# DLRM tower on one core: all ids in gapped runs, five one-hot slots, the last gram unit at the head of the next step, and another last block

## The chip, the cores and the metric

The kernel runs on 1 core of a Trainium2 chip. The metric is the device time of one execution in microseconds. Before the change the median of 3 runs is 390.68 us (390.53 to 391.47).

## What is computed

2048 samples carry 27 ids each. Every id picks a row of 128 numbers from its own table (125,000, 12,500, 1,250 or 1,000 rows). Of each sample's 27 rows all pairwise dot products are formed; the 351 products and 16 dense numbers go through a three-layer network. Everything is float32.

```python
e = jnp.stack([tbl_0[ids[:, 0]], ..., tbl_26[ids[:, 26]]], axis=1)   # 2048 x 27 x 128
xactions = jnp.einsum('bfd,bgd->bfg', e, e)
z = xactions[:, _TRIL_I, _TRIL_J]                                    # 2048 x 351
h = jnp.concatenate([z, dense_ctx], axis=1)
h = jnp.maximum(h @ W_top1 + b_top1, 0.0)                            # 367 -> 512
h = jnp.maximum(h @ W_top2 + b_top2, 0.0)                            # 512 -> 256
y = h @ W_top3                                                       # 256 -> 1
```

## The kernel before

The samples go in 8 blocks of 256, each in two halves of 128. There are no scheduler and no planner: each engine runs a list written out by hand (`first_step`, `step(b)` for b = 1 to 6, `last_step`, `last_layers`), and semaphores tie the lists together.

**Rows from the tables.** 16 of the 27 tables are gathered: GpSimd issues an indirect DMA for each table and half (32 per block, L392) into `emb`, which holds one block; a group of four waits until TensorE has turned the same group of the block before. TensorE turns each group of four (`turn`, L428) into a bank `p_turn`, and ScalarE copies it to `emb_t` (`copy_turned`, L629).

The 11 small tables (ten of 1000 rows, one of 1250) lie in SBUF, split in a high and a low float32r part (L614, L806). A row is picked by a product with a one-hot matrix. VectorE makes it (`make`, L800): one instruction compares the ids of two tables, 512 of them as uint16, with the row number of each of 125 partitions. Banks w = 0 to 4 hold two tables in 8 chunks each, bank 5 the large one in 10 chunks of 256 ids. So a block takes 50 one-hots. They lie in `ONEHOTS` slots in turn; VectorE waits until the product has used the slot, four one-hots ago. A chunk of banks 0 to 4 is four matmuls on TensorE (`pick`, L452), one of bank 5 two. In step b the picks are for block b + 1.

The ids of a bank lie in `ids_wide`, all 128 partitions alike, loaded by SP (`load_wide`). Their layout is `IDS`: a number of runs, their length, and spare ids at the end. Banks 0 to 2 are one run of 512. Banks 3 and 4 are three runs of 171 with a gap of one id between them (513 ids, the last one spare), bank 5 is three runs of 87. The compare reads such ids as a pattern of two dimensions and writes them as one.

**Dot products.** A block's pairwise products are four gram units (`grams(b, v)`, L467: 64 small products each; units 0 and 1 for the first half, 2 and 3 for the second). ScalarE copies a unit to `gram` in SBUF (`copy_gram`, L648), SP stores the whole block to DRAM when unit 3 is copied (`store_gram`, L317, and its wrapped part, L318), and loads it back as z with the pairs on partitions (`load_z`, L257, 12 loads, and two dense ones, L296). z is split in a high part (ScalarE, `high_of_z`, L660) and a low part (VectorE, `low_of_z`, L817).

**Layers.** In step b the three layers of block b - 1 run: layer 1 (L473) after all of z is split, its sums go through ScalarE and VectorE (`layer1_out`, `low_of_hid1`), layer 2 (L494), layer 3 (L510). VectorE copies y (`copy_y`, L828) between the ninth and the tenth one-hot of bank 5.

**The last block** has no picks beside it. `last_step` on TensorE: four turns, gram unit 0, two turns, unit 1, two turns, units 2 and 3, then the layers of block 6. ScalarE copies all eight turns. It also issues the last four z loads of block 6, behind copy_turned(7, 1, 0). high_of_z(6) stands behind copy_gram(7, 3). Then `last_layers`.

## Time and profile before

| | |
|---|---|
| median of 3 runs | 390.68 us |
| the profiled execution | 392.11 us, of which the span of the core is 390.3 |
| TensorE matmuls (PE) | busy 339.9 us, 87% of the span |
| TensorE weight loads (PEld), beside the matmuls | 321.4 us, 82% |
| VectorE (DVE) | 238.3 us, 61% |
| ScalarE (ACT) | 156.6 us, 40% |
| GpSimd (POOL) | 272.1 us, 70% |
| mean granted clock of TensorE, share of full speed | 0.958 |
| chain that ended last, by engine | PE 76%, DVE 8%, issue 5%, DMA 4%, ACT 3%, POOL 2%, SP's queue 1% |

The busy shares are means over three different parts: the start up to about 93 us (tables are loaded and split), six steps of about 41 us each, and the last block from 341 us on. What an edit is worth has to be read from the part in which it lies. "issue" is time in which an engine waited for nothing that the profile shows. In merged rows a number of equal instructions is written as x8, and the time beside it runs from the first one's start to the last one's end.

### The profile page before, as it was taken

Reading aid. Unit: us, or ns where it says so; the run is one execution under the profiler, and the core shown is the slowest. Engines: PE = TensorE matmul, PEld = TensorE weight load, DVE = VectorE, ACT = ScalarE, POOL = GpSimd, SP = SyncE. Lnnn points to the kernel's source line nnn. Section 1 sums busy time; section 2 is a strip of 40 time slices with the busy share of each in tenths; the row PEclk is TensorE's granted clock in tenths of the full one; section 3 lists DMA queues with packets and bytes.
Section 4 is the critical chain, followed back from the end, with each engine's and each line's share of the span. In section 5 each row is a group of like instructions: output and inputs, shape, how many; then the busy total and the mean of one; then the engine's idle time right before and its main releaser. Section 6 shows DMA issues by size and latency. Waiting matters only on the chain.

```text
span 390.3 us, 14063 instructions
## 1 busy us (share of the span) xinstructions
PE 339.9 (87%) x6290; PEld 321.4 (82%) x6290; DVE 238.3 (61%) x467; ACT 156.6 (40%) x266; POOL 272.1 (70%) x274
## 2 busy tenths in 40 slices
PE   0666897768999999999999999999989999975686
PEld 0666886658989899999999999999989999864676
DVE  4688587826964589638953895489655896200211
ACT  2451344312453235524453346334532355243524
POOL 6887757777777787777777777777777777771200
PEclk9997998996999999999999999999999999989688
DMA  6995243356433534244422632263325321341400
GB/s 171 245 244 126 63 132 109 105 148 207 114 74 71 181 89 113 59 145 132 113 61 72 212 107 64 71 203 94 91 66 188 90 56 54 126 145 34 163 14 1
DMA packets 33925, 44.39 MB, mean 114 GB/s; under 512 B 19051, under 2 KB 25832, under 8 KB 33866
## 3 DMA queue, kind: packets, MB, share of 16 engines
q1 hardware_dynamic: 24314, 25.95, 23.3%
q0 software_dynamic: 8512, 17.31, 16.6%
q8 instruction: 49, 0.80, 0.8%
q10 hardware_dynamic: 1040, 0.24, 0.3%
q14 instruction: 10, 0.08, 0.1%
HBM read 32.98 MB, written 10.49 MB: 111 GB/s over the span
## 4 chain that ended last, share of the span: by engine, by line
PE 76%; DVE 8%; issue 5%; DMA 4%; ACT 3%; POOL 2%; SPq 1%; ACTq 0%
PE p_pick L452 40%; PE p_gram L467 12%; PE p_mlp L473 8%; PE p_turn L428 6%; PE p_mlp L494 6%; DVE onehot L800 5%; DMA work<-in_tbl 4%; DVE parts L806 2%; PE p_mlp L510 2%; POOL emb L392 2%; PE p_turn L494 1%; PE p_pick L473 1%; DVE w_parts L811 1%; DMA emb<-in_tbl,idx 1%; ACT emb_t L623 1%
## 5 line engine op out<-in xcount | busy, mean ns | idle before, releaser
L392 POOL DMA_INDIRECT emb<-in_tbl,idx x262 | 268.8, 1026 | 82.9 <-issue 78.6
L800 DVE TENSOR_SCALAR onehot<-ids_wide,row_no 125x512 fp32r<-125x512 uint16 (+2 forms) x382 | 198.9, 579 | 76.6 <-PE p_pick L452 71.7
L452 PE MATMUL p_pick<-onehot,parts 125*128 125x256 f32 x1248 | 172.9, 296 | 24.7 <-DVE parts L806 19.3
L452 PEld LDWEIGHTS p_pick<-onehot,parts 125*128 125x128 f32 x1248 | 161.0, 199 | 27.6 <-issue 17.5
L623 ACT ACTIVATE emb_t<-p_pick 128x512 f32<-128x512 f32 (+1 forms) x46 | 39.8, 866 | 90.6 <-PE p_pick L452 90.6
L467 PE MATMUL p_gram<-emb_t 128*27 128x27 f32 x4096 | 56.0, 194 | 11.3 <-issue 4.9
L467 PEld LDWEIGHTS p_gram<-emb_t 128*27 128x27 f32 x4096 | 45.9, 104 | 22.7 <-issue 13.4
L629 ACT ACTIVATE emb_t<-p_turn 128x512 f32<-128x512 f32 x64 | 46.2, 729 | 38.1 <-PE p_turn L428 38.1
L428 PE MATMUL p_turn<-ident,emb 128*128 128x128 f32 x256 | 39.6, 280 | 1.8 <-DMA emb<-in_tbl,idx 1.4
L473 PE MATMUL p_mlp<-z_parts,w_parts 117*128 117x256 f32 (+2 forms) x252 | 35.0, 297 | 2.1 <-DVE z_parts L817 2.1
L648 ACT ACTIVATE work<-p_gram 128x432 f32<-128x432 f32 x32 | 17.0, 530 | 47.5 <-PE p_gram L467 47.5
L473 PEld LDWEIGHTS p_mlp<-z_parts,w_parts 117*128 117x128 f32 (+2 forms) x252 | 33.1, 203 | 2.2 <-DVE z_parts L817 2.2
L823 DVE TENSOR_TENSOR hid_parts<-work,hid_parts 128x256 fp32r<-128x256 f32 x32 | 13.8, 432 | 31.1 <-ACT hid_parts L672 31.1
L428 PEld LDWEIGHTS p_turn<-ident,emb 128*128 128x128 f32 x256 | 30.5, 144 | 2.8 <-DMA emb<-in_tbl,idx 1.6
L452 PE MATMUL p_pick<-onehot,large_parts 125*128 125x256 f32 x140 | 22.4, 301 | 3.9 <-DVE onehot L800 2.3
L494 PE MATMUL p_mlp<-hid_parts,w_parts 128*128 128x256 f32 x168 | 22.3, 286 | 2.4 <-DVE hid_parts L823 1.5
L494 PEld LDWEIGHTS p_mlp<-hid_parts,w_parts 128*128 128x128 f32 x168 | 20.6, 188 | 3.0 <-DVE hid_parts L823 1.7
L452 PEld LDWEIGHTS p_pick<-onehot,large_parts 125*128 125x128 f32 x140 | 18.5, 189 | 5.4 <-DVE onehot L800 2.5
L817 DVE TENSOR_TENSOR z_parts<-work,z_parts 117x256 fp32r<-117x256 f32 (+2 forms) x24 | 8.7, 417 | 21.0 <-ACT z_parts L660 21.0
L669 ACT ACTIVATE work<-p_mlp,b_sb 128x256 f32<-128x256 f32 x28 | 13.3, 474 | 7.4 <-PE p_mlp L473 6.8
L614 ACT ACTIVATE parts<-work 125x1024 fp32r<-125x1024 f32 x8 | 8.4, 1056 | 13.6 <-DMA work<-in_tbl 13.6
L672 ACT ACTIVATE hid_parts<-work 128x256 fp32r<-128x256 f32 x32 | 13.4, 418 | 1.0
(38 smaller groups left out, 86.4 us busy)
## 6 DMA issues: line engine op xcount, KB each, us to landing
gram_dram<-work SPq DMA_DIRECT2D x8, 864.0 KB, 3.6
work<-in_tbl SPq DMA_DIRECT2D x9, 480.0 KB
emb<-in_tbl,idx POOLq DMA_INDIRECT x262, 4.3
gram_dram<-work SPq DMA_DIRECT2D x8, 416.0 KB, 4.7
ids_wide<-in_ids_p SPq DMA_DIRECT2D x24, 128.2 KB
work<-gram_dram SPq DMA_DIRECT2D x84, 29.2 KB
ids_wide<-in_ids_p SPq DMA_DIRECT2D x15, 129.0 KB, 3.4
emb<-in_tbl SPq DMA_DIRECT2D x2, 480.0 KB
```

The costliest lines, as they stand in the source:

```text
L392: pool.indirect_dma_start(emb[:, h, slot], None, tables[f], bass.IndirectOffsetOnAxis(idx[:, b, h, at:at + 1], 0),).then_inc(landed, 16)
L428: last = pe.transpose(p_turn[r % 2][:, k * P:(k + 1) * P], emb[:, h, g * GROUP + k], ident[:])
L452: last = pe.matmul(p_pick[w % 2][:, cols], rows, onehot[:, hot, cols], start=c == 0 and part == 0 and n == tables_of(w)[0], stop=c == CHUN ...
L467: last = pe.matmul(p_gram[v % 2][32 * q:32 * q + F, k * F:(k + 1) * F], e, e, start=True, stop=True)
L473: last = pe.matmul(bank[:, 0:BLOCK], w1_parts[0:ZK[c], wp, c, n * P:(n + 1) * P], z_parts[0:ZK[c], zp, c], start=c == 0 and wp == zp == 0, ...
L494: last = pe.matmul(bank[:, 0:BLOCK], w2_parts[:, wp, n, m * P:(m + 1) * P], hid1_parts[:, hp, n], start=n == 0 and wp == hp == 0, stop=n = ...
L623: act.activation(embeddings(b % 2, NG + n[0], len(n), 0, BLOCK), p_pick[w % 2][:, 0:width(w)].rearrange("p (n s) -> p s n", s=BLOCK), ACT. ...
L629: act.activation(embeddings(b % 2, g * GROUP, GROUP, h * P, P), p_turn[turns_done(b, h, g) % 2][:].rearrange("p (k s) -> p s k", k=GROUP), ...
L648: act.activation(columns, p_gram[v % 2][:, 0:FILL * F].rearrange("p (k f) -> p f k", f=F), ACT.Copy).then_inc(gram_copied, 1)
L672: act.activation(hid1_parts[:, 0, n], hid[:, n % 2], ACT.Copy).then_inc(hid1_high, 1)
L800: dve.tensor_scalar(onehot[:, made % ONEHOTS, 0:runs * run], ids, row_no[0:ROWS, number:number + 1], None, ALU.is_equal)\
L823: dve.tensor_tensor(hid1_parts[:, 1, n], hid[:, n % 2], hid1_parts[:, 0, n].bitcast(f32), ALU.subtract).then_inc(hid1_split, 1)
```

## The change

1. **ids.** Banks 0 to 2 get the layout of banks 3 and 4: three runs of 171 with gaps. A compare then covers 513 ids. The banks of the last table take less room in `ids_wide`.
2. **slots.** Five one-hot slots instead of four.
3. **gram unit 3.** In steps 2 to 6 unit 3 of the block before is computed after the first four chunks of bank 0, and no longer ahead of bank 5 in its own step; step 6 has its own unit 3 there still. Its copy moves with it, and so does the store: SP issues store_gram(b - 1) at the head of step b, ahead of load_z(b - 1). All wide ids are asked for behind load_z. ScalarE copies turn(b, 1, 1) ahead of high_of_z.
4. **last block.** VectorE copies groups 1 and 3 of each half (`copy_odd`), ScalarE groups 0 and 2, with a semaphore `odd_copied`. ScalarE issues its z loads of block 6 behind copy_turned(7, 0, 2), and high_of_z(6) stands ahead of copy_gram(7, 2).

```diff
--- before.py
+++ after.py
@@ -36,11 +36,13 @@
 CHUNKS = [SMALL] * (PBANKS - 1) + [LARGE]
 FIRST = [SMALL * w for w in range(PBANKS)]
 STEPS = FIRST[-1] + LARGE
-ONEHOTS = 4
-
-
-IDS = [(1, 2 * BLOCK, 0)] * 3 + [(3, 171, 1)] * 2 + [(3, 87, 5)]
+ONEHOTS = 5
+
+
+IDS = [(3, 171, 1)] * 5 + [(3, 87, 5)]
 IDS_WIDE = 3 * (171 + 1)
+IDS_LAST = 3 * (87 + 1)
+IDS_ALL = (PBANKS - 1) * IDS_WIDE + IDS_LAST
 
 PBANKS_0 = 4
 STEPS_0 = SMALL * PBANKS_0
@@ -113,7 +115,7 @@
         emb_t = sb("emb_t", [P, BLOCK, ROWS_T], f32)
         parts = sb("parts", [ROWS, NS, 2, SMALL, D], f32r)
         large_parts = sb("large_parts", [ROWS, 2, LARGE, D], f32r)
-        ids_wide = sb("ids_wide", [P, PBANKS, IDS_WIDE], u16)
+        ids_wide = sb("ids_wide", [P, IDS_ALL], u16)
         row_int = sb("row_int", [P, SMALL + LARGE], i32)
         row_no = sb("row_no", [P, SMALL + LARGE], f32)
         onehot = sb("onehot", [ROWS, ONEHOTS, 2 * BLOCK + 1], f32r)
@@ -168,6 +170,7 @@
         picked_copied = sem("picked_copied")
         turned = sem("turned")
         turned_copied = sem("turned_copied")
+        odd_copied = sem("odd_copied")
         gram_done = sem("gram_done")
         gram_copied = sem("gram_copied")
         gram_stored = sem("gram_stored")
@@ -263,7 +266,7 @@
             def load_wide(b, w):
                 runs, run, _ = IDS[w]
                 n = runs * (run + 1)
-                sp.dma_start(ids_wide[:, w, 0:n], ids_p[b:b + 1, w, 0:n].broadcast_to([P, n]))\
+                sp.dma_start(ids_wide[:, w * IDS_WIDE:w * IDS_WIDE + n], ids_p[b:b + 1, w, 0:n].broadcast_to([P, n]))\
                     .then_inc(wide_in[w], 16)
 
             def load_piece(i):
@@ -352,14 +355,15 @@
                 load_weight(i)
 
             def step(b):
+                if 1 < b < LAST:
+                    store_gram(b - 1)
                 if b > 0:
                     load_z(b - 1)
                 if b + 2 < BLOCKS:
-                    for w in range(PBANKS - 1):
+                    for w in range(PBANKS):
                         wide_ahead(b + 2, w)
-                store_gram(b)
-                if b + 2 < BLOCKS:
-                    wide_ahead(b + 2, PBANKS - 1)
+                if b == 0 or b >= LAST - 1:
+                    store_gram(b)
 
             for b in range(BLOCKS):
                 step(b)
@@ -422,7 +426,14 @@
             def turn(b, h, g):
                 pe.wait_ge(gathered[h][g], (b + 1) * (16 * GROUP))
                 r = turns_done(b, h, g)
-                if r > 2:
+                if b == LAST and (h, g) >= (0, 2):
+
+                    before = h * GROUPS + g - 2
+                    if g % 2:
+                        pe.wait_ge(odd_copied, before // 2 + 1)
+                    else:
+                        pe.wait_ge(turned_copied, last_turn(LAST - 1, 1) + before // 2 + 1)
+                elif r > 2:
                     pe.wait_ge(turned_copied, r - 2)
                 for k in range(GROUP):
                     last = pe.transpose(p_turn[r % 2][:, k * P:(k + 1) * P], emb[:, h, g * GROUP + k], ident[:])
@@ -456,7 +467,11 @@
 
             def grams(b, v):
                 h, part = v // 2, v % 2
-                pe.wait_ge(turned_copied, last_turn(b, h))
+                if b == LAST:
+                    pe.wait_ge(turned_copied, last_turn(LAST - 1, 1) + (h + 1) * GROUPS // 2)
+                    pe.wait_ge(odd_copied, (h + 1) * GROUPS // 2)
+                else:
+                    pe.wait_ge(turned_copied, last_turn(b, h))
                 pe.wait_ge(picked_copied, banks_copied(b, last_bank(b)))
                 if units_done(b, v) > 2:
                     pe.wait_ge(gram_copied, units_done(b, v) - 2)
@@ -539,6 +554,8 @@
             def step(b):
                 turn(b, 0, 0)
                 pick(b + 1, 0, early)
+                if b > 1:
+                    grams(b - 1, 3)
                 turn(b, 0, 1)
                 pick(b + 1, 0, late)
                 turn(b, 0, 2)
@@ -560,7 +577,8 @@
                 pick(b + 1, 4, late)
                 grams(b, 2)
                 layer2(b - 1)
-                grams(b, 3)
+                if b == LAST - 1:
+                    grams(b, 3)
                 pick(b + 1, 5, ahead)
                 layer3(b - 1)
                 pick(b + 1, 5, rest)
@@ -722,6 +740,8 @@
 
             def step(b):
                 copy_turned(b, 0, 0)
+                if b > 1:
+                    copy_gram(b - 1, 3)
                 copy_turned(b, 0, 1)
                 copy_picked(b + 1, 0)
                 copy_turned(b, 0, 2)
@@ -729,8 +749,8 @@
                 copy_picked(b + 1, 1)
                 copy_picked(b + 1, 2)
                 copy_turned(b, 1, 0)
+                copy_turned(b, 1, 1)
                 high_of_z(b - 1)
-                copy_turned(b, 1, 1)
                 copy_gram(b, 0)
                 copy_picked(b + 1, 3)
                 layer1_out(b - 1, 0)
@@ -744,25 +764,24 @@
                 copy_gram(b, 2)
                 layer2_out(b - 1, 0)
                 layer2_out(b - 1, 1)
-                copy_gram(b, 3)
+                if b == LAST - 1:
+                    copy_gram(b, 3)
                 copy_picked(b + 1, 5)
 
             def last_step():
-                for g in range(GROUPS):
-                    copy_turned(LAST, 0, g)
-                copy_gram(LAST, 0)
-                copy_turned(LAST, 1, 0)
+                copy_turned(LAST, 0, 0)
+                copy_turned(LAST, 0, 2)
                 act.wait_ge(z_split, (LAST - 1) * ZCHUNKS)
                 act.wait_ge(gram_stored, LAST * 16)
                 act.wait_ge(wrap_stored, LAST * 16)
                 load_pairs(act, (LAST - 1) % 2, 2, z_in[2])
-                copy_turned(LAST, 1, 1)
+                copy_gram(LAST, 0)
+                copy_turned(LAST, 1, 0)
                 copy_gram(LAST, 1)
                 copy_turned(LAST, 1, 2)
-                copy_turned(LAST, 1, 3)
+                high_of_z(LAST - 1)
                 copy_gram(LAST, 2)
                 copy_gram(LAST, 3)
-                high_of_z(LAST - 1)
                 for n in range(N1):
                     layer1_out(LAST - 1, n)
 
@@ -796,7 +815,7 @@
                         dve.wait_ge(onehot_used, made - ONEHOTS)
                     number = c if CHUNKS[w] == SMALL else SMALL + c
                     runs, run, _ = IDS[w]
-                    ids = bass.AP(ids_wide, w * IDS_WIDE, [[PBANKS * IDS_WIDE, ROWS], [run + 1, runs], [1, run]])
+                    ids = bass.AP(ids_wide, w * IDS_WIDE, [[IDS_ALL, ROWS], [run + 1, runs], [1, run]])
                     dve.tensor_scalar(onehot[:, made % ONEHOTS, 0:runs * run], ids,
                                       row_no[0:ROWS, number:number + 1], None, ALU.is_equal)\
                         .then_inc(onehot_made, 1)
@@ -822,6 +841,12 @@
                     dve.wait_ge(hid1_high, b * N1 + (n + 1))
                     dve.tensor_tensor(hid1_parts[:, 1, n], hid[:, n % 2], hid1_parts[:, 0, n].bitcast(f32),
                                       ALU.subtract).then_inc(hid1_split, 1)
+
+            def copy_odd(h, g):
+                r = turns_done(LAST, h, g)
+                dve.wait_ge(turned, r)
+                dve.tensor_copy(embeddings(LAST % 2, g * GROUP, GROUP, h * P, P),
+                                p_turn[r % 2][:].rearrange("p (k s) -> p s k", k=GROUP)).then_inc(odd_copied, 1)
 
             def copy_y(b):
                 dve.wait_ge(y_done, b + 1)
@@ -870,6 +895,9 @@
                 make(b + 1, 5, range(LARGE - 1, LARGE))
 
             def last_step():
+                for h in range(HALVES):
+                    copy_odd(h, 1)
+                    copy_odd(h, 3)
                 low_of_z(LAST - 1)
                 low_of_hid1(LAST - 1)
                 copy_y(LAST - 1)
```

The line numbers in the rows of the changed kernel are its own (L463 is `pick`, L439 `turn`, L482 `grams`, L488, L509 and L525 the layers, L819 the one-hot, L848 `copy_odd`).

TensorE from the middle of one step to the head of the next (steps 2 and 3), before:

```order
L467 MATMUL p_gram<-emb_t 27x27 x64
L494 MATMUL p_mlp<-hid_parts,w_parts 128x256 x24
L467 MATMUL p_gram<-emb_t 27x27 x64
L452 MATMUL p_pick<-onehot,large_parts 128x256 x10
L510 MATMUL p_mlp<-w_sb,work 128x1 x4
L452 MATMUL p_pick<-onehot,large_parts 128x256 x10
L428 MATMUL p_turn<-ident,emb 128x128 x4
L452 MATMUL p_pick<-onehot,parts 128x256 x16
L428 MATMUL p_turn<-ident,emb 128x128 x4
```

The same place now:

```order
L482 MATMUL p_gram<-emb_t 27x27 x64
L509 MATMUL p_mlp<-hid_parts,w_parts 128x256 x24
L463 MATMUL p_pick<-onehot,large_parts 128x256 x10
L525 MATMUL p_mlp<-w_sb,work 128x1 x4
L463 MATMUL p_pick<-onehot,large_parts 128x256 x10
L439 MATMUL p_turn<-ident,emb 128x128 x4
L463 MATMUL p_pick<-onehot,parts 128x256 x16
L482 MATMUL p_gram<-emb_t 27x27 x64
L439 MATMUL p_turn<-ident,emb 128x128 x4
```

One gram unit has gone from behind layer 2 to behind the first four chunks of bank 0.

ScalarE in the last block, from its first turn copies to the first layer output, before:

```order
L629 ACTIVATE emb_t<-p_turn 128x128x4 x4
L648 ACTIVATE work<-p_gram 128x27x16
L629 ACTIVATE emb_t<-p_turn 128x128x4
L257 DMA work<-gram_dram 117x1x64 x4
L629 ACTIVATE emb_t<-p_turn 128x128x4
L648 ACTIVATE work<-p_gram 128x27x16
L629 ACTIVATE emb_t<-p_turn 128x128x4 x2
L648 ACTIVATE work<-p_gram 128x27x16 x2
L660 ACTIVATE z_parts<-work 117x256
L660 ACTIVATE z_parts<-work 122x256
L660 ACTIVATE z_parts<-work 128x256
L669 ACTIVATE work<-p_mlp,b_sb 128x256
```

And now:

```order
L647 ACTIVATE emb_t<-p_turn 128x128x4 x2
L260 DMA work<-gram_dram 117x1x64 x4
L666 ACTIVATE work<-p_gram 128x27x16
L647 ACTIVATE emb_t<-p_turn 128x128x4
L666 ACTIVATE work<-p_gram 128x27x16
L647 ACTIVATE emb_t<-p_turn 128x128x4
L678 ACTIVATE z_parts<-work 117x256
L678 ACTIVATE z_parts<-work 122x256
L678 ACTIVATE z_parts<-work 128x256
L666 ACTIVATE work<-p_gram 128x27x16 x2
L687 ACTIVATE work<-p_mlp,b_sb 128x256
```

Four turn copies are gone from ScalarE, its four z loads stand ahead of the first gram copy, and z is split ahead of the last two.

## Rows read from the trace of the kernel before

**Rows 1.** Windows: us, then busy us of PE, PEld, DVE, ACT, POOL, clock, DMA, GB/s.

```profile
217.17:258.40 41.23, 40.74 (x795) 39.02 (x794) 28.79 (x59) 17.98 (x32) 31.82 (x31) 1.00 0.38 111
```

**Rows 2.** Waits of PE, 134 to 341 us, all there are: total, times, longest.

```profile
PE p_mlp L494 <- issue: 1.0, 1, 1.0
```

**Rows 3.** Timeline of DVE, packed and gapped bursts: start, us, instruction.

```profile
55.37 3.34 DVE L800 TENSOR_SCALAR onehot<-ids_wide,row_no 125x512 fp32r<-125x512 uint16 x8
...
103.62 5.33 DVE L800 TENSOR_SCALAR onehot<-ids_wide,row_no 125x513 fp32r<-125x513 uint16 x8
```

**Rows 4.** Timeline of DVE: tenth one-hot of bank 5, then bank 0.

```profile
256.91 3.94 DVE L800 TENSOR_SCALAR onehot<-ids_wide,row_no 125x261 fp32r<-125x261 uint16 x9
```

**Rows 5.** Timeline of PE at the places of the walk.

```profile
89.40 3.75 PE L452 MATMUL p_pick<-onehot,parts 125*128 125x256 f32 x16 [1.78 <-DVE onehot L800]
...
107.14 0.60 PE L428 MATMUL p_turn<-ident,emb 128*128 128x128 f32 x4
...
258.15 2.15 PE L452 MATMUL p_pick<-onehot,parts 125*128 125x256 f32 x16
...
273.37 0.60 PE L428 MATMUL p_turn<-ident,emb 128*128 128x128 f32 x4
...
277.91 2.32 PE L473 MATMUL p_mlp<-z_parts,w_parts 117*128 117x256 f32 x18
...
294.88 1.69 PE L467 MATMUL p_gram<-emb_t 128*27 128x27 f32 x128
```

**Rows 6.** Timeline of DVE at the start.

```profile
24.13 1.71 DVE L800 TENSOR_SCALAR onehot<-ids_wide,row_no 125x512 fp32r<-125x512 uint16 x4
...
30.85 2.70 DVE L800 TENSOR_SCALAR onehot<-ids_wide,row_no 125x513 fp32r<-125x513 uint16 x4
```

**Rows 7.** Timeline of SP's queue, gram stores and z loads.

```profile
131.20 0.33 SPq L317 DMA_DIRECT2D gram_dram<-work  x1
...
136.18 6.54 SPq L257 DMA_DIRECT2D work<-gram_dram  x8
...
255.21 0.33 SPq L317 DMA_DIRECT2D gram_dram<-work  x1
...
258.81 6.81 SPq L257 DMA_DIRECT2D work<-gram_dram  x8
...
269.49 0.53 SPq L296 DMA_DIRECT2D work<-in_dense_t  x1
...
297.49 0.33 SPq L317 DMA_DIRECT2D gram_dram<-work  x1
```

**Rows 8.** DMA issues over the whole span: KB each, median us to landing.

```profile
work<-gram_dram POOLq DMA_DIRECT2D x4, 29.2 KB, 2.1
```

**Rows 9.** Timeline of all engines in the last block.

```profile
354.97 0.66 PE L428 MATMUL p_turn<-ident,emb 128*128 128x128 f32 x4 [1.35 <-DMA emb<-in_tbl,idx]
...
356.43 1.38 PE L467 MATMUL p_gram<-emb_t 128*27 128x27 f32 x135 [0.80 <-ACT emb_t L629]
...
359.94 1.21 PE L467 MATMUL p_gram<-emb_t 128*27 128x27 f32 x121 [2.13 <-issue]
...
363.21 6.69 PE L473 MATMUL p_mlp<-z_parts,w_parts 117*128 117x256 f32 x36 [2.07 <-DVE z_parts L817]
...
367.52 2.42 POOL L257 DMA_DIRECT2D work<-gram_dram  x4 [14.12 <-DMA gram_dram<-work]
```

**Rows 10.** Timeline of DVE and POOL at a z split.

```profile
233.92 1.09 DVE L817 TENSOR_TENSOR z_parts<-work,z_parts 117x256 fp32r<-117x256 f32 x3
...
234.02 1.80 POOL L392 DMA_INDIRECT emb<-in_tbl,idx  x1 [0.30 <-issue]
```

**Rows 11.** Windows in the last block, columns as in rows 1.

```profile
353.00:361.20 8.20, 3.86 (x265) 3.17 (x264) 0.00 (x0) 2.96 (x6) 0.41 (x1) 1.00 0.11 27
...
361.20:368.10 6.90, 4.88 (x23) 4.89 (x24) 1.52 (x4) 2.94 (x8) 0.58 (x1) 0.51 0.52 203
...
378.30:381.70 3.40, 3.40 (x18) 3.40 (x18) 0.00 (x0) 0.04 (x1) 0.00 (x0) 0.50 0.00 0
```

## The prediction

> **What bounds the kernel now.** I read the page first, then the stages, the waits, and TensorE and VectorE side by side over one step. In the step from 217.17 to 258.40 TensorE works 40.74 of 41.23 us [rows 1], and from 134 to 341 us nothing but a missing instruction holds it, once, for 1.0 us: no wait for VectorE, none for a gather [rows 2]. So in the steady steps TensorE sets the time, and VectorE (28.79 us busy) waits for it. GpSimd's gathers never stop, but only one wait in the whole trace is for them, 1.35 us before the last turn [rows 9]. At both ends it is otherwise: at the start one-hots and table splits stand on the path, in the last block the chain runs through copies, grams, z split and layers.
>
> **What the change costs a one-hot.** Eight packed 512-wide compares take 3.34 us and four 1.71, so one starts every 0.41 us (1.63 / 4) and takes 0.49; eight gapped ones take 5.33 and four 2.70, so one starts every 0.655 us and is ready 0.74 after its start [rows 3, 6]. The change makes 24 more per block gapped, those of banks 0 to 2: 24 x 0.24 = 5.9 us more VectorE time per step. Of 41.23 - 28.79 = 12.4 us idle this is free only if it falls into the idle time. It doesn't quite. The order on VectorE is nine one-hots of bank 5, copy_y (which waits for layer 3), the tenth, then bank 0: it can't run ahead, however many slots there are.
>
> The walk over one step, in the times of the step that begins at 256.5: the tenth one-hot of bank 5, released by copy_y, at 256.91, bank 0's first 0.4 later at 257.3 [rows 4]. With five slots none of the next 27 has to wait for a slot (TensorE has released the fifth before it by then, the tightest by some hundredths). The 28th, chunk 3 of bank 3, starts at 257.3 + 27 x 0.655 = 275.0 and is ready at 275.8; its matmuls take 0.5, so turn(b,1,1) stands at 276.3. Before, it stood at 273.37. The gram unit at the head takes 1.7 (the one of 294.88) from the tail [rows 5] of the step, so 273.37 + 1.7 = 275.1 would be no loss. The loss is 1.2 us per step, 1.17 with the third digits, for b = 2 to 6: **+5.85**. TensorE's need for the 28 is 258.15 to 273.37 plus 1.7, or 16.9 us, against 18.1 on VectorE: the head unit covers more than half of the hole, not all. Bounds: 0 if the first one-hot could start 1.2 earlier, 2.9 per step if the gram unit covered nothing. Behind this point VectorE has slack: its four last one-hots of bank 3 are made while grams(b,0) runs.
>
> Step 1 has no head unit, but TensorE enters it slowly (16 matmuls in 3.75 us against 2.15, rows 5), at 89.40, 0.04 after its first one-hot is ready, which so started at 88.8. Then 88.8 + 27 x 0.655 + 0.8 + 0.5 = 107.7 for turn(1,1,1), against 107.14 [rows 5]: **+0.6**.
>
> **The start.** Four packed one-hots between two splits took 1.71, four gapped 2.70 [rows 6]: +1.0 for a group on the path. Two groups, "early" of banks 1 and 2, lie so: 2 x 1.0. Of the groups "late" the fifth slot lets the first one-hot begin without a release, which gives back some 0.4 each time, twice: 1.2 us at the start of pick(0,3). Block 1's bank 0, again a group "late", gives back some 0.3. I take **+0.9**, between 0.5 and 2.0 (nothing given back). Later splits wait for tables that SP loads after the split before, and hide the slower one-hots of blocks 1's banks 1 and 2.
>
> **The gram unit and z.** store_gram now follows the head unit: its grams end at 262.3, 0.9 later the store is issued (from 296.57 to 297.49), the z loads begin 3.6 after it (255.21 to 258.81), the last of them starts 10.7 after the first (269.49) and lands some 2.1 later, as GpSimd's loads of this kind do [rows 5, 7, 8]: 279.5. Before, that was 271.6, with over 5 us to spare. The two halves of the split, some 0.4 each (three take 1.09, rows 10): 280.3. layer1 is due 4.54 after turn(b,1,1) (273.37 to 277.91), at 280.8. It fits by 0.5 us, and SP issues 12 loads there, one after another, with ScalarE waiting in high_of_z and VectorE in low_of_z; behind them only work that is due later. For steps in which a store lands late I put **+0.5** in all. One store took 5.0 until the loads began, not 3.6 (131.20 to 136.18): 1.4 later, less the 0.5, so bounds of 0 and 0.9 per step. Wide ids move behind z on SP's queue: needed a whole step later, nothing. Taking grams(b,3) out from between layer 2 and pick 5 leaves pick 5's first half, 1.5 us, ahead of layer 3, for the copy of layer 2's second sum.
>
> **The last block.** Before: the copy of turn(LAST,1,1) stands behind four z loads on ScalarE's queue; the last turn waits 1.35 for its gather to 354.97, copy, grams at 356.43, no instruction for 2.13, grams at 359.94, copy, z split, and layer1 at 363.21 after 2.07 of waiting [rows 9]. After: the loads are issued while grams(LAST,0) runs (from about 344), VectorE copies (1,1) at once, the gather is in, and turns (1,2) and (1,3) stand at 352.96 and 353.4. VectorE's copy of a turn has no row: between 0.49 (the packed compare) and 1.0, I take the gapped compare's 0.74, as wide. Grams at 354.85, **-1.6**. The z split is done by then: layer1 follows the grams directly, **-2.05**. The first four turns gain 0.1. Sum **-3.75**; the stall of 2.13 stays. Behind it gram_stored and wrap_stored are 1.6 earlier and ScalarE's loads, which wait for layer1_out, 3.75 earlier. GpSimd's loads after the wrap began at 367.52, now 365.9; ScalarE's then begin at about 366.8 at the earliest by the layers, so the layers still set it, and all 3.75 pass through.
>
> **GpSimd.** What packed one-hots hold back in the gathers goes. It buys only the 1.35 us counted above, since no other turn waits [rows 2, 9]. The Trainium skill says in "SBUF — State Buffer", section "Who interferes with whom", that a VectorE instruction with two SBUF inputs contends with a GpSimd one that reads SBUF, not with one that only writes. By that the z split would still hold a gather back if the gather reads; the gather that starts 0.1 us after the three subtractions of a z split took 1.80 us [rows 10], so the trace agrees. The sum is the same either way; only how long the gathers will be hangs on it.
>
> **Sum.** 0.9 + 0.6 + 5.85 + 0.5 - 3.75 = +4.1. The profiled execution took 392.11 (span 390.3), 1.4 above the median of 390.68; it would be 396.2, and the median 394.8 us.
>
> **Rivals.**
> A, the forecast, own range 392.5 to 397.5: 55%.
> B, the clock. In the last block the clock stood at half from 361.20 to 368.10, after a stretch in which TensorE worked 3.86 of 8.20 us [rows 11], and layer1 ran in it from 363.21. If it stays up, since that idle time shrinks by 3.6 us, layer1's 36 matmuls take twice the 2.25 or so of 18 (rows 5), not 6.7 us: -2.2, and if the stretch at 378.3 to 381.7 goes too, -1.7. Then 390.9, no change. Against it: the stalls and thin grams remain. 13%.
> C, the other side: VectorE keeps up. The mechanism is the head unit and the fifth slot as cover of the whole deficit; it decides if a one-hot starts every 0.61 us (0.655 - 1.2 / 27) or if bank 0's first starts 1.2 earlier. Then 5.85 and the 0.5 fall away: 390.68 + 1.5 - 3.75 = 388.4, faster. For it: VectorE idles 12.4 us per step. Against it: that idle time lies where all slots are full, in banks 4 and 5, and 0.655 holds in bursts of four and of eight, at 30 and at 103 us. 15%.
> D, z comes late: every store lands as the one of 131.20 did, and TensorE waits 0.9 for z in each of five steps instead of 0.5 in all: +4.0 more, 398.8. For it: a new time of day for store and loads, beside ids and gathers. Against it: the other stores shown took 3.6. 12%.
> That one-hots stay fast although gapped, rows 3 exclude. 5% is for what I don't see, a shifted instruction fetch (2.13 once, 1.0 once) above all, either way.
>
> **Numbers.** Faster by over 0.3% (1.2 us, about what a measurement here can tell): C and a part of the rest, 17%. Within 0.3%: B and the low edge of A, 13%. Slower: 70%. Range 388.2 to 399.0: it takes in C's time, A, B and D.
>
> **What would show it.** Of the changed kernel: VectorE's 32 gapped one-hots in one burst of about 21 us after copy_y without a wait for TensorE; TensorE waiting for one-hots, some 0.4 before the head unit and 0.8 in banks 2 and 3; steps of 42.4 us; even gathers with a long one beside the z split; last gathers landed some 10 us before their turns; z split that ends 0.5 us before layer1 needs them; layer1 of the last block right behind the grams. Wrong it is if steps stay at 41.2 (C), if TensorE waits for z_parts in the steps (D), or if the last layers run at full clock (B).

## The result, and the profile after

| | before | after |
|---|---|---|
| median | 390.94 us (390.53 to 391.47, 4 runs) | 400.1 us (396.24, 398.31, 401.89, 407.41) |
| the profiled execution | 392.11, span 390.3 | 396.24, span 394.1 |
| granted clock of TensorE in it | 0.958 | 0.974 |
| VectorE busy | 238.3 us | 280.1 us |
| GpSimd busy | 272.1 us | 257.0 us |

The change makes the kernel slower: the ratio of the comparable runs is 1.0163, 95% interval 1.0096 to 1.0229. In the run of 407.41 us the clock stood at 0.833 over the whole span, so the ratio leaves it out; the median of the other three is 398.31. The same kernel in a second set of executions gave a ratio of 1.0104 (0.9991 to 1.0218), so the loss is 1 to 1.6%, and only the first interval excludes that there is none. The forecast was 394.8 (388.2 to 399.0): the 398.31 lies inside the range by 0.7 us, the 400.1 of all four outside it. Its sign came out, and VectorE's pace as the main loss; its size was too small, and the profiled execution, forecast at 396.2, came out at 396.24 by luck, because two large errors cancel.

The page of the changed kernel, costliest groups of instructions (busy time, mean ns of one | idle time before them and what ended it):

```profile
L396 POOL DMA_INDIRECT emb<-in_tbl,idx x262 | 253.8, 969 | 94.4 <-issue 78.0
L819 DVE TENSOR_SCALAR onehot<-ids_wide,row_no 125x513 fp32r<-125x513 uint16 (+1 forms) x382 | 239.0, 692 | 45.1 <-PE p_pick L463 40.8
L482 PE MATMUL p_gram<-emb_t 128*27 128x27 f32 x4096 | 56.0, 195 | 12.5 <-issue 6.4
```

VectorE's one-hots now take 239.0 us in all (198.9 before). The gathers, which took 1026 ns each on average, take 969.

Step 2 on VectorE, from copy_y of step 1 to the split of z (timeline: start, us, instruction, idle time before it):

```profile
133.22 0.16 DVE L853 COPY y_sb<-p_mlp 128x2 f32<-128x2 f32 x1
133.30 6.37 DVE L819 TENSOR_SCALAR onehot<-ids_wide,row_no 125x261 fp32r<-125x261 uint16 x10
140.04 15.15 DVE L819 TENSOR_SCALAR onehot<-ids_wide,row_no 125x513 fp32r<-125x513 uint16 x23 [0.38 <-PE p_pick L463]
155.12 0.75 DVE L836 TENSOR_TENSOR z_parts<-work,z_parts 117x256 fp32r<-117x256 f32 x2
156.53 0.43 DVE L836 TENSOR_TENSOR z_parts<-work,z_parts 128x256 fp32r<-128x256 f32 x1 [0.67 <-ACT z_parts L678]
```

One tenth one-hot of bank 5 and 32 gapped ones stand in one burst behind copy_y, 23 of them in 15.15 us: 0.655 from start to start, as in [rows 3]. There is one wait in it, 0.38 us for a slot; of the VectorE waits in the next four steps at the same place three are of 0.37 to 0.46, and the one in step 4, where TensorE lacks an instruction, is of 1.89. TensorE beside it:

```profile
134.69 2.51 PE L463 MATMUL p_pick<-onehot,parts 125*128 125x256 f32 x16
137.13 1.82 PE L482 MATMUL p_gram<-emb_t 128*27 128x27 f32 x128
138.88 0.66 PE L439 MATMUL p_turn<-ident,emb 128*128 128x128 f32 x4
...
143.94 6.82 PE L463 MATMUL p_pick<-onehot,parts 125*128 125x256 f32 x48
...
153.21 0.60 PE L439 MATMUL p_turn<-ident,emb 128*128 128x128 f32 x4
...
201.10 2.43 PE L488 MATMUL p_mlp<-z_parts,w_parts 117*128 117x256 f32 x18 [0.79 <-DVE z_parts L836]
...
226.21 0.21 PE L482 MATMUL p_gram<-emb_t 128*27 128x27 f32 x2 [1.33 <-issue]
```

A group of 16 picks takes 2.51 where it took 2.15 [rows 5], and 48 take 6.82: between them TensorE waits for one-hots, each time too briefly to be printed. The turn of group 1 of the second half, turn(b,1,1), stands 19.99 us behind copy_y at 133.22. The two waits shown last are disturbances in later steps: z late, and an instruction missing inside the gram unit at the head.

To see where a step lost its time I cut each at that turn. The first part, from copy_y to turn(b,1,1), holds VectorE's burst; the second runs from there to the next copy_y. In the kernel before, the first part takes 16.70 to 16.74 us and the second 24.45 to 24.58, once 25.64 (0.96 of it a missing instruction). In the changed kernel, steps 2 to 6:

| | 2 | 3 | 4 | 5 | 6 |
|---|---|---|---|---|---|
| first part | 19.99 | 20.08 | 21.50 | 19.99 | 19.99 |
| second part | 22.54 | 23.36 | 23.68 | 22.99 | 24.70 |

The 24.70 of step 6 holds its own gram unit 3 besides.

TensorE's gram units themselves are slower in these steps. From the first matmul of a unit to what follows it, the 20 units of steps 2 to 6 take 35.6 us in the kernel before, 1.78 each; the 21 of the changed kernel take 40.1, 1.91 each, with one of 3.26 (the head unit of step 4) and several of 2.0 to 2.3.

The last block, TensorE of the changed kernel:

```profile
353.14 1.04 PE L439 MATMUL p_turn<-ident,emb 128*128 128x128 f32 x8
354.67 1.06 PE L439 MATMUL p_turn<-ident,emb 128*128 128x128 f32 x8 [0.49 <-ACT emb_t L647]
356.58 1.74 PE L482 MATMUL p_gram<-emb_t 128*27 128x27 f32 x128 [0.84 <-ACT emb_t L647]
358.25 1.09 PE L439 MATMUL p_turn<-ident,emb 128*128 128x128 f32 x8
...
361.68 1.09 PE L439 MATMUL p_turn<-ident,emb 128*128 128x128 f32 x8
363.62 0.25 PE L482 MATMUL p_gram<-emb_t 128*27 128x27 f32 x6 [0.84 <-ACT emb_t L647]
...
367.61 1.70 PE L482 MATMUL p_gram<-emb_t 128*27 128x27 f32 x123 [1.98 <-issue]
369.23 1.29 PE L488 MATMUL p_mlp<-z_parts,w_parts 117*128 117x256 f32 x5
```

Layer 1 begins when the last gram unit ends, there is no wait for a gather, and the stall ahead of unit 3 stayed (1.98, before 2.13 [rows 9]). The same block in windows (columns as in rows 1):

```profile
353.10:366.80 13.70, 9.51 (x423) 8.02 (x422) 3.90 (x7) 5.81 (x11) 0.00 (x0) 1.00 0.24 70
366.80:370.20 3.40, 2.60 (x127) 2.54 (x127) 0.00 (x0) 0.53 (x1) 0.00 (x0) 0.50 0.02 5
370.20:391.70 21.50, 17.15 (x133) 15.94 (x131) 4.57 (x12) 9.61 (x23) 2.42 (x4) 1.00 0.23 80
```

One stretch of 3.40 us is at half clock. The kernel before had three in its last block, those of [rows 11] and this one, beside its first gram units:

```profile
341.50:347.60 6.10, 4.21 (x125) 3.23 (x124) 0.00 (x0) 3.04 (x5) 4.58 (x6) 1.00 0.58 179
347.60:351.00 3.40, 3.34 (x74) 2.72 (x77) 0.00 (x0) 1.14 (x2) 2.70 (x3) 0.50 0.36 93
```

The balance of the two profiles, cut at copy_y (133.03 and 340.33 us before, 133.22 and 352.04 after; one gram unit of 1.74 us has left the first part for the second):

| part | forecast | measured | a second profile |
|---|---|---|---|
| start and step 1, without the unit | +1.5 | +1.9 | 0.0 |
| steps 2 to 6, without the unit | +6.35 | +9.8 | +10.5 |
| last block | -3.75 | -7.9 | -5.8 |
| sum | +4.1 | +3.8 | +4.8 |

The second profile is that of the changed kernel run again, below.

### The profile page after: what moved, and what is told of

Read it like the earlier page. It is cut to its first block, busy times and chain, and to the rows that moved or that the text cites. A ratio compares the mean times of both kernels' runs of the same rounds, so it can differ in the third digit from the quotient of the medians.

```text
span 394.1 us, 14067 instructions
## 1 busy us (share of the span) xinstructions
PE 345.4 (88%) x6290; PEld 320.8 (81%) x6290; DVE 280.1 (71%) x471; ACT 153.7 (39%) x262; POOL 257.0 (65%) x274
## 3 DMA queue, kind: packets, MB, share of 16 engines
q1 hardware_dynamic: 24314, 25.97, 22.9%
## 4 chain that ended last, share of the span: by engine, by line
PE 68%; DVE 8%; DMA 7%; SPq 6%; issue 5%; ACT 4%; ACTq 0%
PE p_pick L463 34%; PE p_gram L482 13%; PE p_mlp L488 8%; PE p_mlp L509 5%; PE p_turn L439 5%; SPq L260 5%; DVE onehot L819 5%; DMA work<-in_tbl 4%; DMA gram_dram<-work 2%; DVE parts L825 2%; PE p_mlp L525 2%; DMA work<-in_dense_t 1%; PE p_turn L509 1%; DVE w_parts L830 1%; ACT emb_t L647 1%
## 5 line engine op out<-in xcount | busy, mean ns | idle before, releaser
L396 POOL DMA_INDIRECT emb<-in_tbl,idx x262 | 253.8, 969 | 94.4 <-issue 78.0
L819 DVE TENSOR_SCALAR onehot<-ids_wide,row_no 125x513 fp32r<-125x513 uint16 (+1 forms) x382 | 239.0, 692 | 45.1 <-PE p_pick L463 40.8
L463 PE MATMUL p_pick<-onehot,parts 125*128 125x256 f32 x1248 | 183.7, 301 | 24.8 <-DVE parts L825 19.8
L463 PEld LDWEIGHTS p_pick<-onehot,parts 125*128 125x128 f32 x1248 | 164.5, 198 | 35.5 <-issue 16.6
L482 PE MATMUL p_gram<-emb_t 128*27 128x27 f32 x4096 | 56.0, 195 | 12.5 <-issue 6.4
L482 PEld LDWEIGHTS p_gram<-emb_t 128*27 128x27 f32 x4096 | 46.2, 106 | 23.3 <-issue 14.6
L647 ACT ACTIVATE emb_t<-p_turn 128x512 f32<-128x512 f32 x60 | 43.7, 731 | 34.1 <-PE p_turn L439 34.0
L439 PE MATMUL p_turn<-ident,emb 128*128 128x128 f32 x256 | 38.6, 276 | 0.5 <-ACT emb_t L647 0.5
L488 PE MATMUL p_mlp<-z_parts,w_parts 117*128 117x256 f32 (+2 forms) x252 | 33.8, 289 | 1.7 <-DVE z_parts L836 1.0
L488 PEld LDWEIGHTS p_mlp<-z_parts,w_parts 117*128 117x128 f32 (+2 forms) x252 | 31.5, 193 | 2.3 <-DVE z_parts L836 1.4
L439 PEld LDWEIGHTS p_turn<-ident,emb 128*128 128x128 f32 x256 | 29.5, 141 | 1.0 <-issue 0.7
L463 PE MATMUL p_pick<-onehot,large_parts 125*128 125x256 f32 x140 | 20.9, 294 | 3.6 <-DVE onehot L819 2.3
L509 PE MATMUL p_mlp<-hid_parts,w_parts 128*128 128x256 f32 x168 | 22.0, 286 | 1.5 <-DVE hid_parts L842 1.5
L509 PEld LDWEIGHTS p_mlp<-hid_parts,w_parts 128*128 128x128 f32 x168 | 20.5, 188 | 1.9 <-DVE hid_parts L842 1.7
L463 PEld LDWEIGHTS p_pick<-onehot,large_parts 125*128 125x128 f32 x140 | 18.2, 194 | 4.1 <-DVE onehot L819 2.5
L260 POOL DMA_DIRECT2D work<-gram_dram x4 | 2.4, 622 | 25.9 <-DMA gram_dram<-work 25.9
```

What stands on the lines that cost most here:

```text
L260: eng.dma_start(z[0:ZROWS, c, q * SPAN:(q + 1) * SPAN], pairs).then_inc(loaded, 16)
L396: pool.indirect_dma_start(emb[:, h, slot], None, tables[f], bass.IndirectOffsetOnAxis(idx[:, b, h, at:at + 1], 0),).then_inc(landed, 16)
L439: last = pe.transpose(p_turn[r % 2][:, k * P:(k + 1) * P], emb[:, h, g * GROUP + k], ident[:])
L463: last = pe.matmul(p_pick[w % 2][:, cols], rows, onehot[:, hot, cols], start=c == 0 and part == 0 and n == tables_of(w)[0], stop=c == CHUN ...
L482: last = pe.matmul(p_gram[v % 2][32 * q:32 * q + F, k * F:(k + 1) * F], e, e, start=True, stop=True)
L488: last = pe.matmul(bank[:, 0:BLOCK], w1_parts[0:ZK[c], wp, c, n * P:(n + 1) * P], z_parts[0:ZK[c], zp, c], start=c == 0 and wp == zp == 0, ...
```

## Experiments

Twelve kernels, one of them the changed kernel again, ran in three groups. Within a group all ran on one chip with the kernel before beside them, and each ratio is to that. The kernel before itself had medians of 393.12, 393.63 and 392.82 us there, with executions between 389.9 and 398.7: a spread of some two per cent that no single profile shows, so the intervals carry the verdicts and the profiles the places.

### Group 1: the parts of the change

**e_ids**: the kernel before, and only the ids gapped.

```diff
-IDS = [(1, 2 * BLOCK, 0)] * 3 + [(3, 171, 1)] * 2 + [(3, 87, 5)]
+IDS = [(3, 171, 1)] * 5 + [(3, 87, 5)]
```

> The kernel before with only the ids of banks 0 to 2 gapped; four slots, gram unit 3 and the last block as before. Theory 1, VectorE's pace: without the gram unit ahead of it TensorE waits 2.9 us for one-hots in each of steps 2 to 6, 1 in step 1 and 1.5 at the start, against 1.35 for the gather that is no longer late: 390.9 + 14.5 + 2.5 - 1.35 = about 406.5. Theory 2, the shorter gathers pay for it: under 395.

Measured 411.31 us, ratio 1.0467 (1.0403 to 1.0531). First part of a step 19.70 us, five times within 0.02, against 16.7; the copy_y of step 1 at 139.95 against 133.03. So 3.0 us per step, and 6.9 at the start. Without a gram unit or more slots as cover VectorE sets the first part, as the walk said. The start is the surprise: four slots and gapped ids cost 6.9 us there. Of the two theories the first holds, with 5 us more than its 406.5.

**e_flat**: the changed kernel with banks 0 to 2 packed again.

```diff
-IDS = [(3, 171, 1)] * 5 + [(3, 87, 5)]
+IDS = [(1, 2 * BLOCK, 0)] * 3 + [(3, 171, 1)] * 2 + [(3, 87, 5)]
```

> The changed kernel with the ids of banks 0 to 2 packed again; five slots, the gram unit at the head and the last block stay. Theory 1, VectorE's pace costs the steps: without the gapped one-hots TensorE waits for none in the steps, which fall to about 41.3 us, but layer1 is due 1.2 us earlier than in the changed kernel while the z loads are not, so each of five steps waits some 0.7 us for z: 390.9 - 2.2 - 1.6 + 3.5 = about 391, spread over several us. Theory 2, z is not late there: 387. Theory 3, the pace is not the cause of the longer steps: 396 or more.

Measured 391.58 us, ratio 0.9946 (0.9906 to 0.9985). The first part takes 18.5 us, which is the old 16.7 and the unit (19.59 once, with a missing instruction of 0.87). The second takes 22.9 to 23.4 in three steps, 27.05 in step 4, and 25.63 in step 6, which holds its own unit. The two largest waits of TensorE between 134 and 355 us:

```profile
PE p_mlp L488 <- DVE z_parts L836: 2.5, 1, 2.5
PE p_gram L482 <- issue: 2.0, 5, 0.9
```

With packed ids TensorE came to layer 1 earlier than z did in one of five steps, by 2.5 us, and 3.4 us at half clock follow that wait (240.9 to 244.3). That is rival D's mechanism, once. The gram units count for more: the 21 in the steps take 42.3 us, 5.6 above 1.75 each. Against the changed kernel's 1.0163 the gapping of banks 0 to 2 is thus what makes it slower: with them packed the same kernel is at 0.9946, and the intervals don't touch.

**e_end**: the kernel before with the new last block alone (its `last_step` lists, `copy_odd`, the waits on `odd_copied`).

> The kernel before with only the new last block (VectorE copies half the turns, z split ahead, ScalarE's z loads earlier); ids, slots and gram units as before. Theory 1, the last block saves by its own edits: the z split gives 2.05 us, the first turns 0.1, but packed one-hots still hold the gathers back, so the last turn still waits for its gather (1.35) and the 1.6 are not to be had: 388.7 us. If the clock in the last block also stays up, as in the changed kernel: 385. Theory 2, the gain of the last block in the changed kernel came from the earlier gathers: 390 or more here.

Measured 391.61 us, ratio 0.9967 (0.9924 to 1.001): no difference that the runs can tell. Steps as before. From copy_y of step 6 to the end 48.5 us against 50.0: the order's gain ahead of layer 1 is there (19.65 from the first turn to layer 1 against 21.74), although unit 0 takes 5.50 in a half-clock stretch from 347.7 to 354.6. But the next such stretch, 361.4 to 368.2, now covers layer 1 from its start at 361.3, and from there to copy_y it takes 14.76 against 12.96. Up to 388 us TensorE is at half clock for 13.6 us of the last block, as before. So the 7.9 us of the changed kernel are not the new order alone.

**e_zroom**: the changed kernel with gram unit 1, and its copy on ScalarE, ahead of layer 1, to give z 1.8 us more room. Of the diff, TensorE's part:

```diff
                 pick(b + 1, 3, late)
+                grams(b, 1)
                 layer1(b - 1, range(0, 2))
                 turn(b, 1, 2)
                 layer1(b - 1, range(2, N1))
-                grams(b, 1)
```

> The changed kernel with gram unit 1 computed ahead of layer1 in each step instead of behind it, so that z has 1.75 us more before layer1 needs it; the work is the same. Theory 1, the z loads arrive within half a microsecond of their need, and what makes the changed kernel's executions differ (396.2 to 401.9) is how late they are: no wait for z in the steps, a median of 395 to 396, and a spread under 2 us, as the kernel before has. Theory 2, the spread comes from the clock or from instruction fetches: as wide as before, median 398.

Measured 408.9 us (402.57 to 411.85), ratio 1.0441 (1.0347 to 1.0534), slower than the changed kernel, where 395 to 396 was expected. No wait for z is left in its trace, but other ones came: 3.3 us for instructions in gram units, and copies of hidden sums that VectorE does later hold up bank 4's one-hots. The rows for this, TensorE in step 4 (the last one's 16 picks take 2.17 in the changed kernel):

```profile
244.05 1.54 PE L482 MATMUL p_gram<-emb_t 128*27 128x27 f32 x117
247.07 0.29 PE L482 MATMUL p_gram<-emb_t 128*27 128x27 f32 x11 [1.47 <-issue]
247.29 3.90 PE L488 MATMUL p_mlp<-z_parts,w_parts 117*128 117x256 f32 x18
...
255.93 2.71 PE L463 MATMUL p_pick<-onehot,parts 125*128 125x256 f32 x16
```

So late z is not all that spreads the steps; the experiment moved too much to price it.

### Group 2: the changed kernel again, its neighbours, and a better one

**e_after2**: the changed kernel once more.

> The changed kernel once more, beside the others of this group. Theory W (the walk through VectorE plus stalls that it can't absorb): 396 to 402 us, about 1.6% above the kernel before, with steps of 42.5 us where nothing stalls and of 43.4 to 45.2 where an instruction is missing inside VectorE's burst or z is late; which steps are the long ones may differ from the first profile. Last block again 42 us from the sixth copy_y to the end, with at most one stretch of 3.4 us at half clock. Rival: the long steps have a fixed place (z late by the order on SP's queue), and the same steps (b = 2 to 4) are long by the same amounts.

Measured 398.77 us (396.2 to 402.39), ratio 1.0104 (0.9991 to 1.0218). The steps, from one copy_y to the next, take 43.9, 42.78, 44.66, 43.64 and 44.59 (with the extra unit), against 42.53, 43.44, 45.18, 42.98 and 44.69. The first part is again 19.95 to 19.99, and in step 4 21.22; step 4 has its missing instruction in the head unit both times (1.33 and 0.99 us), while z was late in step 3 the first time (0.79) and in step 2 the second (1.19). So one disturbance has a fixed place (e_flat and e_zroom have it in step 4 too) and the other wanders. The 21 gram units take 41.3 us here, 40.1 there. The last block took 44.2 us, not 42: its half-clock stretch was 6.8 us long, not 3.4 as I expected.

**e_nohead**: the changed kernel with gram unit 3, its copy, the store and ScalarE's split of z where they stood before. Of the diff, TensorE's part:

```diff
                 pick(b + 1, 0, early)
-                if b > 1:
-                    grams(b - 1, 3)
...
-                if b == LAST - 1:
-                    grams(b, 3)
+                grams(b, 3)
```

> All ids gapped, five slots, the new last block, but gram unit 3 and its store where they stood before. Theory W: the gram unit no longer covers 1.7 us of VectorE's deficit, so each of the steps 2 to 6 is 1.7 us longer than the 42.5 of an undisturbed step, 44.2; z is in time, so the spread above that is small: 403 to 406 in all, 1 to 2% above the changed kernel. Rival (the late store costs as much as the gram unit covers): the same as the changed kernel, 397 to 401.

Measured 401.86 us, ratio 1.0215 (1.0134 to 1.0296), 0.8% above e_after2 where theory W wanted 1 to 2%, and the intervals of the two overlap, so the runs do not separate them. Profile: the five steps sum to 219.0 us, those of the changed kernel without the extra unit to 217.1 and 217.8. The gram unit at the head, which should have covered 1.74 us five times, gives back 1.1 to 1.9 us in all. The parts say why. VectorE makes its 33 one-hots in one burst, with no wait for a slot:

```profile
222.10 0.16 DVE L846 COPY y_sb<-p_mlp 128x2 f32<-128x2 f32 x1
222.18 21.42 DVE L812 TENSOR_SCALAR onehot<-ids_wide,row_no 125x261 fp32r<-125x261 uint16 x33
```

The first part is 19.52, so with the unit inside it (19.99) the unit costs 0.47 there and not nothing: 2.4 in five steps. z is in time in every step, where the changed kernel waits 1.0 and 1.2 us for it. And the 20 gram units take 34.6 us; those of the changed kernel, without the one extra, take 3.7 and 4.9 us more in the two profiles. All five kernels with the unit at the head (after, e_after2, e_flat, e_zroom, e_head2) have this: 3.0 to 5.6 us above 1.75 a unit in the steps. Of the nine others eight have -0.6 to 1.0, and e_best 2.2. The gaps of over 0.1 us inside them end by "issue"; what makes the units slower no run shows. So of 8.7 us (five units of 1.74) the place of the unit loses 2.4 in the first parts, some 4 to 5 in gram units and 1.0 to 1.2 to z.

**e_slots**: the kernel before with five slots (and the closer layout of `ids_wide` that makes room for them).

```diff
-ONEHOTS = 4
+ONEHOTS = 5
```

> The kernel before with five one-hot slots and nothing else. Theory W: the fifth slot lets a burst of one-hots begin before a slot is released, which at the start, where one-hots are on the path, gives 2.9 us; the steady steps wait for nothing and stay at 41.2 us: 387.5 to 388.5, 0.7% faster. Rival (slots are worth nothing, the earlier copy_y of the kernel with packed ids came from the splits): 390.5 to 391, no change.

Measured 389.94 us, ratio 0.9877 (0.9804 to 0.995): faster, by 1.2% where 0.7% was expected. The copy_y of step 1 stands at 131.26 (1.8 earlier), and three of five steps take 40.6 to 40.7 instead of 41.2, which I had not expected: in those the second part is 24.0 to 24.1, not 24.5. In the profile all of 4.3 us is gained by 336.02, the copy_y of step 6, and then lost again. TensorE in the last block:

```profile
344.88 0.66 PE L430 MATMUL p_turn<-ident,emb 128*128 128x128 f32 x4 [1.27 <-DMA emb<-in_tbl,idx]
...
349.34 0.66 PE L430 MATMUL p_turn<-ident,emb 128*128 128x128 f32 x4 [0.21 <-DMA emb<-in_tbl,idx]
354.24 1.11 PE L430 MATMUL p_turn<-ident,emb 128*128 128x128 f32 x4 [4.25 <-DMA emb<-in_tbl,idx]
```

The last turn stands at 354.24, against 354.97 in the kernel before [rows 9], although TensorE came 4.3 us earlier. Here is a second bound: GpSimd. Besides, TensorE is at half clock for 17 us from 350.0, in this wait and behind it. The profiled execution, 392.01, is the slowest of four (the fastest 388.56), and over all of them the slots do gain: the profile shows where a gain can be lost, not that it always is. (The two profiles are of different chips; of their spans, 390.1 and 390.3, I take the places of the waits, and of the ratio the gain.)

**e_best**: packed ids, five slots, gram unit in its old place, new last block. Its diff to the changed kernel is e_nohead's and e_flat's together.

> Packed ids in banks 0 to 2, five slots, the new last block; gram unit 3, its copy, its store and ScalarE's high_of_z stand where they stood before. Theory W: steps of 41.2 to 41.5 us as before, since both things that lengthen them are gone (the gapped one-hots, and the store that came late before the z loads); start 2.9 us shorter by the fifth slot; last block 3 to 8 us shorter by its order and, if the clock stays up, by that: 381 to 387, 1 to 2.5% faster than before. Rival (the gram unit at the head of the step is what saves time, the slots nothing): no gain over the kernel with only the new last block, 391.

Measured 389.49 us (385.59 to 390.09), ratio 0.9846 (0.9758 to 0.9934), the best ratio of all, though within the interval of e_slots and of e_mix1 below. The time lies above the 381 to 387 that I expected, the ratio within the 1 to 2.5%. Steps are as expected, 41.2 to 41.6; the five are 2.2 us longer than those of e_slots, and the 20 gram units in them take 37.2 us against 34.4. The two kernels have the same lists up to there, so this is a difference between executions. From copy_y of step 6 to the end it takes 51.8 us, longer than before: TensorE waits 0.69 and 3.95 us for gathers, and 17 us are at half clock. GpSimd there:

```profile
349.92 0.94 POOL L395 DMA_INDIRECT emb<-in_tbl,idx  x1 [0.30 <-issue]
351.16 0.94 POOL L395 DMA_INDIRECT emb<-in_tbl,idx  x1 [0.30 <-issue]
```

Its last gather starts at 351.16, in e_slots at 351.74, and in the kernel before at 352.46: with packed ids GpSimd goes from gather to gather without a pause that TensorE causes, and ends there however fast TensorE is (e_flat, also without a pause, at 349.35).

### Group 3: how much is to be gapped, and the unit four chunks later

**e_mix1, e_mix2, e_mix0**: e_best with some of banks 0 to 2 gapped.

```diff
-IDS = [(1, 2 * BLOCK, 0)] * 3 + [(3, 171, 1)] * 2 + [(3, 87, 5)]
+IDS = [(1, 2 * BLOCK, 0)] * 2 + [(3, 171, 1)] * 3 + [(3, 87, 5)]                       # e_mix1
+IDS = [(1, 2 * BLOCK, 0)] * 1 + [(3, 171, 1)] * 4 + [(3, 87, 5)]                       # e_mix2
+IDS = [(3, 171, 1)] + [(1, 2 * BLOCK, 0)] * 2 + [(3, 171, 1)] * 2 + [(3, 87, 5)]       # e_mix0
```

> Packed ids, five slots and the new last block, but bank 2 gapped and banks 0 and 1 packed. Theory G (GpSimd's gathers are the second bound: with all of banks 0 to 2 packed the last gather starts at 351 to 352.5 us however fast TensorE is, 15 us later than it needs; a gapped bank takes 5 us off that): VectorE has 3 us of slack in a step before TensorE waits for it (16.60 us from copy_y to the turn of group 1 of the second half with packed ids, 19.52 with three gapped banks, 5.9 us more on VectorE), one bank costs 1.96, so steps stay within 0.2 us of the 41.2 to 41.6 with packed ids; the last gather starts at 346 to 347; the wait of 3.95 us in the last block goes, and with it most of the 17 us at half clock: 382 to 385 against 389.5, 1 to 1.5% faster. Rival (the wait in the last block has nothing to do with the one-hots): last gather at 351, 389 to 390.

> As before it, but banks 1 and 2 gapped and only bank 0 packed. Theory G: 3.9 us more on VectorE in a step against 3 of slack: head of the step 17.4 to 17.8 us, steps 42.0 to 42.4, so 4 us lost in five steps against the kernel with one gapped bank; the gathers, 10 us early, have nothing left to give: 386 to 389. Rival (the more gapped, the faster, since the gathers gain 5 us a bank): under 383.

> As the first, but bank 0 is the gapped one, and banks 1 and 2 packed. Theory G: what counts is the sum of VectorE's time up to the last one-hot that TensorE needs, so long as slots are full before a gapped bank; ahead of bank 0 they are not, since VectorE comes from copy_y with nothing made ahead. So TensorE waits 4 x 0.13 us or so in each half of bank 0 and can't get it back: steps 0.5 to 1.0 us longer than with bank 2 gapped, 385 to 389. Rival (only the sum counts): the same time as with bank 2 gapped.

| | banks gapped of 0 to 2 | first part, us | mean gather, ns | last gather | median, us | ratio |
|---|---|---|---|---|---|---|
| e_best | none | 16.6 | 1030 | 351.16 | 389.49 | 0.9846 (0.9758 to 0.9934) |
| e_mix1 | 2 | 17.17 | 1020 | 352.56 | 388.0 | 0.9875 (0.9822 to 0.9929) |
| e_mix0 | 0 | 17.25 | 1039 | 353.61 | 392.17 | 0.998 (0.9943 to 1.0018) |
| e_mix2 | 1, 2 | 17.74 | 991 | 346.62 | 392.61 | 0.9979 (0.9941 to 1.0016) |
| e_nohead | 0, 1, 2 | 19.52 | 976 | 351.18 (held back by turns) | 401.86 | 1.0215 (1.0134 to 1.0296) |

The medians of e_mix1, e_mix2 and e_mix0 all lie above what I expected (382 to 385, 386 to 389, 385 to 389).

Theory G's wall is there, but not the price that I gave it. A gapped bank 2 takes 2.6 us off the gathers (10 ns of 262), not 5, and a gapped bank 0 adds to them; the 1020 lies inside the 1017 to 1032 ns by which kernels with packed banks differ among themselves, and the 1039 is 7 above. Two banks take most of the gain. That packed one-hots are what slows a gather can be read from single ones: in the kernel before the 63 gathers that run beside packed one-hots alone take 1.09 us on average, the 83 beside gapped ones alone 0.94, and none of these more than 0.95. Besides, one-hots that are slower at the start delay TensorE's first turns and so the whole chain: GpSimd waits 4.31 us for a turn at 56.16 in e_mix1, and not at all there in e_best. So e_mix1's wait of 3.6 us in the last block stayed, against my expectation, in its one profile, which is of the slowest of its six executions (391.39, the fastest 385.39). The first part gets 0.6 us longer for one bank and 1.1 for two, then 1.8 more for the third. Which bank is gapped hardly matters for the first part (17.17 and 17.25), but the runs do tell the two apart: e_mix0 is 4 us slower than e_mix1, and the intervals don't touch. In the profiles the copy_y of step 1 stands 2.4 us later in e_mix0 and the five steps are 0.9 longer, which is not the 0.5 to 1.0 a step that I expected; the cause of the whole difference stays open. The profile of e_mix2 shows a last block with the gathers in. Its profiled execution took 388.04 us, and TensorE's last block waits for no gather:

```profile
344.09 1.04 PE L438 MATMUL p_turn<-ident,emb 128*128 128x128 f32 x8
345.61 1.07 PE L438 MATMUL p_turn<-ident,emb 128*128 128x128 f32 x8 [0.48 <-ACT emb_t L643]
347.51 1.76 PE L481 MATMUL p_gram<-emb_t 128*27 128x27 f32 x128 [0.84 <-ACT emb_t L643]
349.21 1.09 PE L438 MATMUL p_turn<-ident,emb 128*128 128x128 f32 x8
```

But its other nine executions took 388.8 to 395.6, and the ratio of 0.9979 says that it is no faster than the kernel before. The profile is of the fastest of the ten: what differs in the others isn't in any trace.

**e_head2**: the changed kernel with TensorE's gram unit behind all eight chunks of bank 0, and ScalarE's copy of it behind copy_turned(b, 0, 1). TensorE's part:

```diff
-                if b > 1:
-                    grams(b - 1, 3)
                 turn(b, 0, 1)
                 pick(b + 1, 0, late)
+                if b > 1:
+                    grams(b - 1, 3)
```

> The changed kernel with TensorE's gram unit behind all eight chunks of bank 0, four chunks later. The changed kernel takes 19.99 us from copy_y to the turn of group 1 of the second half, where the forecast's walk gave 19.6; VectorE's slots fill up while TensorE computes the unit (0.38 us of waiting at 140.04). Theory S (slots): four chunks later VectorE has less of a lead, no slot wait is left, and the head takes 19.5 to 19.7, 0.3 to 0.5 less per step; the store is 2.4 us later and TensorE waits 1 to 2.4 us for z in most steps: 400 to 406 in all. Rival (the 0.4 is from elsewhere): head 19.99 as now.

Measured 414.41 us, ratio 1.0485 (1.0404 to 1.0565). The first part is 20.0 to 20.3, no shorter, so theory S falls as I wrote it. But VectorE's timeline shows the wait for a slot again, just later:

```profile
320.47 8.99 DVE L819 TENSOR_SCALAR onehot<-ids_wide,row_no 125x261 fp32r<-125x261 uint16 x14
329.89 12.53 DVE L819 TENSOR_SCALAR onehot<-ids_wide,row_no 125x513 fp32r<-125x513 uint16 x19 [0.43 <-PE p_pick L463]
```

It follows the unit. While TensorE is busy with the unit and the turn behind it (1.77 and 0.36 us) VectorE makes three one-hots ahead, and all five slots are full; from then on the burst is 0.4 us late. In the other four steps the wait is 0.37 to 0.64. VectorE had no less lead at the second place; that TensorE waits for every chunk there and never lets it grow is my reading, as those waits are too brief to print. Most of the rest of the loss is z: TensorE waits 1.69, 2.87, 4.75, 0.83 and 1.90 us for its split, 12.0 in all, for a store that goes out 2.6 us later (9.5 us behind copy_y, 6.95 in the changed kernel). Three of these waits, those of 2.87, 4.75 and 1.90, are each followed or overlapped by a stretch at half clock (205.8 to 209.2, 253.6 to 260.4, 349.2 to 352.6), in steps that have none in the kernel before. I had expected 1 to 2.4 a step and 400 to 406 us; z slips by more than its store. So the changed kernel's order leaves z next to no room, as the forecast had it with 0.5 us.

### What the last block's first gram unit tells

The experiments together bear on where the part of the last block that I had not forecast came from. Unit 0 of the last block, from its first matmul to the next turn, beside the start of GpSimd's last gather, from the timelines of all 14 profiles:

| | unit 0 starts | last gather starts | unit 0 takes | first turn to layer 1 |
|---|---|---|---|---|
| before | 344.99 | 352.46 | 3.58 | 21.74 |
| e_slots | 340.66 | 351.74 | 2.30 | 26.30 |
| e_end | 345.11 | 349.00 | 5.50 | 19.65 |
| e_best | 340.81 | 351.16 | 3.79 | 23.27 |
| e_mix1 | 342.81 | 352.56 | 3.01 | 22.70 |
| e_mix0 | 346.10 | 353.61 | 4.95 | 20.06 |
| e_flat | 348.83 | 349.35 | 2.66 | 17.34 |
| e_mix2 | 347.51 | 346.62 | 1.70 | 16.44 |
| after | 356.58 | 348.83 | 1.67 | 16.09 |
| e_after2 | 355.41 | 347.51 | 1.48 | 15.90 |
| e_nohead | 357.72 | 351.18 | 1.40 | 15.83 |
| e_zroom | 359.59 | 351.37 | 1.68 | 16.90 |
| e_ids | 365.91 | 358.48 | 1.56 | 21.18 |
| e_head2 | 373.19 | 362.55 | 1.52 | 16.32 |

Where gathers were still being issued it took 2.3 to 5.5 us, in most with missing instructions or half clock in it; where they were over, 1.4 to 1.7. Half clock alone is not the reason: in e_slots, e_mix1 and e_flat unit 0 ran at full clock and took 2.30, 3.01 and 2.66. There is no exception in this place, and e_ids shows it with the old order of the last block. But that gathers are the cause is not shown, and two things speak against gathers alone. In the steps of the kernel before, where gathers run all the time, each of the 20 gram units takes 1.6 to 2.0 us ([rows 5] has one of 1.69). And unit 1 of the changed kernel's last block takes 2.41, from 359.27, with no gather left. No run took the gathers away by themselves. That they end early in the changed kernel is the other face of what makes it slow: TensorE comes 12 us later.

## Why the forecast was right or wrong

**The walk: right in kind, one link wrong.** A gapped one-hot every 0.655 us, one burst of 32 behind copy_y, and TensorE waiting for one-hots: all as written [rows 3, 4]. e_ids and e_nohead show it with the unit in its old place. The turn that the walk puts 19.64 behind copy_y stands at 19.52 in e_nohead, where no unit is at the head. The link that failed is "none of the next 27 has to wait for a slot". I had checked the slots against TensorE's pace in the kernel before and put the unit in without asking what VectorE does during it. It fills the slots and stops for 0.34 to 0.46 us, so the first part is 19.99: 0.35 us in each of five steps, +1.8 (and 1.2 to 1.5 more once, where an instruction of the unit came late and the slots stood full still longer). With six slots the wait should go; no run tried it.

**The term of 5.85 + 0.5 was too small by 3.4 us.** It measured 9.8, and 10.5 in the second profile. The first parts sum to 101.55, 3.35 above five times 19.64; the second ones are 0.5 above the steps before without the unit, where I gave 0.5 for late z. In the second profile it is 2.9 and 1.7. The steps before hold a missing instruction that cost 1.1; without it the second parts are 1.7 and 2.8 above. z explains 1.0 and 1.2 of that. Slower gram units are the rest, a term that I had put at nothing. The missing instruction in the unit at the head, 1.33 and 0.99 us in step 4 of both, I had put among the unforeseen 5%. Each lengthened its first part by 0.2 us more than its own length (1.5 and 1.2). So did the one of 0.96 in the kernel before (1.1), where TensorE is the bound: neither kernel wins such a stall back.

**The start: the sum was near, its terms weren't.** I had 2.0 for gapped groups, 1.1 back for the slots and 0.6 for step 1. The experiments have 6.9 for the ids with four slots, and the fifth slot gives most of it back (the copy_y of step 1 at 139.95 in e_ids, and at 134.21 in e_nohead with five slots). They are some 2.6 and 5 times what I took. One start is a rough measure, though: the changed kernel, its second profile and e_head2 have the same lists up to there, and their copy_y stands at 133.22, 131.30 and 132.38. That the sum came near is luck in the same degree; by the second profile it is 0.0 where I had 1.5.

**z: the margin of 0.5 us was about right, and too thin.** In step 2 the last part of the split ends at 156.96, 0.8 before layer 1 at 157.76; in step 3 TensorE waits 0.79, in step 4 0.23. In the second profile TensorE waits 1.19 once. Rival D (5 x 0.9) did not happen in the changed kernel. e_flat waits once, for 2.5, and only e_head2, whose store is later still, waits in all five steps.

**The last block: the term of -3.75 was mis-sized by 4.1.** From the first turn to turn(1,2): before 11.49, after 8.54, -2.95 where I had -0.1; of this 1.9 is unit 0, which no longer runs into the half clock at 347.6 and has no gathers beside it, and which of the two counts is not shown. From there to the last units' grams: 3.47 to 1.94, -1.53 where I had -1.6. To layer 1: 6.78 to 5.61, -1.17 where I had -2.05. Behind it: -0.75 and -1.42 for the two blocks' layers, together -2.2 of the 3.9 that rival B had. In the second profile the first of these is lost again to a half-clock stretch of 6.8 us (14.51 from layer 1 to copy_y against 12.21 and, before, 12.96). So B's mechanism came, beside A. I had put them as rivals, and they were no alternatives: one is a loss in the steps, the other a gain behind them. VectorE's copy of a turn takes 0.70 to 0.71 us, taken as 0.74.

**Rival C fell.** The head unit and the fifth slot do not let VectorE keep up. The gram unit's place buys 1.1 to 1.9 us of the 8.7 that it saves if nothing else moves.

**GpSimd.** As forecast the gathers are even, with a long one beside the z split:

```profile
153.92 0.94 POOL L396 DMA_INDIRECT emb<-in_tbl,idx  x1 [0.30 <-issue]
155.17 1.52 POOL L396 DMA_INDIRECT emb<-in_tbl,idx  x1 [0.30 <-issue]
156.99 0.95 POOL L396 DMA_INDIRECT emb<-in_tbl,idx  x1 [0.30 <-issue]
```

That gather of 1.52 us starts 0.05 us after the first of two subtractions that take 0.75 together. The Trainium skill, in "SBUF — State Buffer", section "Who interferes with whom", lets a two-input VectorE instruction hold up a GpSimd one that reads SBUF; the trace agrees, as it did before. What I missed is the other side of "buys only the 1.35 us". It holds for a kernel whose TensorE is not faster than before. It does not for one that is: in the profiles of e_slots and e_best the waits for gathers sum to 5.7 and 4.6 us.

**The median.** The rows are of one execution, which was the fastest of four. I carried the profile's 1.4 us offset over as if it were fixed, and gave the median no spread of its own. The steps of the changed kernel spread by 2.6 us among themselves in one profile, where those before, but for one stall, spread by 0.2; the runs spread by 5.7 us against 0.9. The 0.9 is of four executions; in the experiments the kernel before spreads by 4.8 us and more, so that the change widens the spread is not shown. That the median of 398.3 (400.1 with all four) lies 3.5 us and more above the forecast may in part be this; no trace shows the slower executions.

## What to carry to other kernels

A buffer between two engines has to be checked against the gap that the consumer makes, not only against its pace: a unit put at the head to give the producer time stops the producer as soon as the slots are full. A unit that moves can also cost more where it lands and elsewhere: here the gram units as a whole got 3 to 5 us slower, and the forecast had no term for that. And when an engine off the path is within a microsecond or two of being late, as the gathers were with 1.35 us, then what speeds up the rest can end there: in its profile the kernel with five slots was 4.3 us ahead at the sixth copy_y and 0.2 at the end, though over all its executions it kept a gain of 1.2%.

## What the runs showed of the hardware

- The 128 small matmul records of gram unit 0 in the last block took 1.4 to 1.7 us in the seven profiles in which the gathers were over and 2.3 to 5.5 in the seven in which they were not, and what ended the gaps was "issue" or nothing shown. In the steps of the kernel before a unit takes 1.6 to 2.0 us with gathers beside it, so gathers alone don't explain it.
- With one gram unit moved to the head of the next step the 21 units of the steps took 3.0 to 5.6 us more than 1.75 each, in five profiles of five.
- An indirect DMA takes 0.94 us on GpSimd undisturbed. Beside packed one-hots alone one takes 1.09 us on average in the kernel before, beside gapped ones alone 0.94. The mean over the kernel is 1017 to 1032 ns with banks 0 to 2 packed, and 965 to 979 with them gapped; one gapped bank of three changes little (1020, or 1039), two most of it (991).
- TensorE's half-clock stretches in the last block of the changed kernel were 3.4 us in one execution and 6.8 in another, the program being the same.
